# A reordering inside the first two blocks of the own stage of a linear-attention kernel, and of the ScalarE copies of its prefix stage

**Profiler page.** One profiled execution on the slowest core, in us unless ns is written; L12 is line 12 of the kernel. 1 busy time (PEld: TensorE's weight loads), 2 busy tenths in 40 slices (PEclk: granted clock), 3 DMA queues, 4 the chain that ended last, 5 costly groups with the idle time before them and its releaser, 6 DMA issues.

```text
span 507.8 us, 7321 instructions; the slowest of 8 cores (505.7 to 507.8 us)
## 1 busy us (share of the span) xinstructions
PE 452.0 (89%) x2380; PEld 218.0 (43%) x2380; DVE 304.6 (60%) x526; ACT 166.2 (33%) x182; POOL 105.5 (21%) x170
## 2 busy tenths in 40 slices
PE   6699998999976966967969697999999999998996
PEld 2464444444432322323434343444444444444553
DVE  2748554545545645646546473765766776676676
ACT  1785445253344222223141514113113212312141
POOL 1751102466670011010101111010010011101220
PEclk9599999999999888979989898999999999999999
DMA  7999425577844233130102020211221421121114
GB/s 234 206 222 193 127 85 107 121 172 182 186 149 127 78 124 102 66 124 28 56 2 83 1 83 1 84 43 41 85 72 53 124 85 25 58 84 43 43 41 167
DMA packets 15957, 49.59 MB, mean 98 GB/s; under 512 B 2202, under 2 KB 2202, under 8 KB 15920
## 3 DMA queue, kind: packets, MB, share of 16 engines
q1 hardware_dynamic: 9072, 31.51, 19.3%
q0 software_dynamic: 6272, 15.52, 15.0%
q10 hardware_dynamic: 576, 2.10, 1.3%
HBM read 47.32 MB, written 8.39 MB: 110 GB/s over the span
## 4 chain that ended last, share of the span: by engine, by line
PE 75%; DVE 8%; issue 6%; ACT 4%; POOL 3%; DMA 2%; DVEq 0%; ACTq 0%; POOLq 0%; SPq 0%
PE PS L345 46%; PE PS L472 11%; PE PS L492 10%; PE PS L318 4%; ACT lnc L769 2%; PE PS L337 2%; DVE bn L566 2%; DMA XT<-x_pre 2%; DVE bn L567 2%; POOL rs L899 1%; PE PS L454 1%; PE PS L329 1%; POOL nb L902 1%; ACT lnT L777 1%; DVE KP L719 1%
## 5 line engine op out<-in xcount | busy, mean ns | idle before, releaser
L345 PE MATMUL PS<-lnT,WV 128*128 128x512 bf16 x496 | 126.5, 406 | 0.0
L345 PE MATMUL PS<-lnT,WK 128*128 128x512 bf16 x496 | 115.6, 380 | 3.0 <-ACT lnT L777 3.0
L803 ACT ACTIVATE TH<-PS 128x512 f32<-128x512 f32 x32 | 19.1, 598 | 187.8 <-PE PS L345 187.8
L345 PEld LDWEIGHTS PS<-lnT,WV 128*128 128x128 bf16 x496 | 50.5, 104 | 60.3 <-issue 12.8
L345 PEld LDWEIGHTS PS<-lnT,WK 128*128 128x128 bf16 x496 | 47.8, 98 | 62.8 <-issue 6.9
L769 ACT ACTIVATE lnc<-XT,nb,rs 128x1024 bf16<-128x1024 f32 x27 | 33.5, 1240 | 97.0 <-POOL nb L902 97.0
L318 PE MATMUL PS<-ident_t,lnc 128*128 128x128 bf16 x256 | 23.8, 250 | 44.8 <-ACT lnc L769 40.1
L345 PE MATMUL PS<-lnT,WR 128*128 128x512 bf16 x256 | 62.2, 387 | 0.0
L472 PE MATMUL PS<-WO,yT 128*128 128x512 bf16 x256 | 57.9, 379 | 0.0
L492 PE MATMUL PS<-WF,ln2T 128*128 128x512 bf16 x256 | 57.7, 379 | 0.0
L719 DVE TENSOR_TENSOR KP<-KP,PS 128x512 f32<-128x512 f32 x32 | 22.0, 687 | 56.9 <-PE PS L345 56.7
(11 more groups left out here) (98 smaller groups left out, 431.5 us busy)
## 6 DMA issues: line engine op xcount, KB each, us to landing
XT<-x_own SPq DMA_DIRECT2D x18, 512.0 KB, 5.8
XR<-x_own SPq DMA_DIRECT2D x14, 512.0 KB, 3.9
out<-X SPq DMA_DIRECT2D x14, 512.0 KB, 2.7
XT<-x_pre SPq DMA_DIRECT2D x10, 512.0 KB, 8.6
X<-WfT POOLq DMA_DIRECT2D x8, 512.0 KB, 3.9
WK<-WkT POOLq DMA_DIRECT2D x8, 256.0 KB, 14.4
WV<-WvT POOLq DMA_DIRECT2D x8, 256.0 KB, 16.3
WR<-WrT POOLq DMA_DIRECT2D x8, 256.0 KB, 5.2
```

The costliest lines, as they stand in the source:

```text
L345: ins = e.matmul(psum, W[:, m * 1024 + kc * 128: m * 1024 + (kc + 1) * 128], lnT[:, o:o + 512], start=(kc == 0), stop=(kc == 7))
L803: e.activation(out=TH[i % 2][:], in_=bank(0), func=AF.Tanh, scale=0.5).then_inc(a_th, 1)
```

**Old kernel.**

| what | before |
|---|---|
| time, median of 3 runs (lowest to highest) | 510.08 us (509.37 to 510.1) |
| the profiled execution's own time | 509.65 us |
| its span on the slowest core | 507.8 us |
| busy: PE, DVE, ACT, POOL | 452.0, 304.6, 166.2, 105.5 us |
| first K product of own step 0, 8, 16 begins | 149.71, 228.27, 321.64 us |
| window 146 to 233 us: PE busy, DVE busy, granted clock | 65.75, 47.93 us, 0.86 |
| window 233 to 328 us: PE busy, DVE busy, granted clock | 78.84, 54.95 us, 0.93 |
| window 328 to 460 us: PE busy, DVE busy, granted clock | 132.00, 90.67 us, 1.00 |
| idle of PE ahead of the turns of chunks 24 to 31 | 4.33, 4.41, 4.41, 5.11, 3.69, 4.85, 3.81, 3.81 us |
| idle of PE ahead of own step 0 (for a ScalarE copy) | 2.99 us |
| idle of PE in prefix steps 7 and 8 | 0.56, 1.23, 1.10 us |

**Task.**

```python
# x: (4, 4096, 1024) f32
h = layernorm(x)
r = sigmoid(h @ Wr.T); k = h @ Wk.T; v = h @ Wv.T
dec = sigmoid(decay); scale = exp(t * log(dec))        # t: position in the sequence
state = cumsum(k * v / clip(scale, 1e-10), axis=time) * scale
x = x + rmsnorm(r * state, ln_w) @ Wo.T
W2 = W + up_aux @ (lora_up @ (lora_down @ down_aux))   # low rank: 1024x50, 50x4, 4x100, 100x1024
x = x + layernorm(x) @ W2.T + b
```

**Patch.** The turn of an own chunk moves from between K and V to between V and R. The statistics of chunks 24 to 31 move from the end of VectorE's even step to just behind its first operation. The low-rank pieces are spread one to a step over steps 0 to 9, the last one ahead of R in step 9; for that, two operands get buffers of their own. In the prefix stage ScalarE's copies of turned chunks go ahead of the decay and of the normalisation of the same step.

```diff
--- before.py
+++ after.py
@@ -99,8 +99,8 @@
 
         da = yT[0:100, 4096:5120]
         m1 = yT[0:4, 5120:6144]
-        uaT = yT[0:50, 6144:7168]
-        m2 = yT[0:50, 7168:8192]
+        uaT = sb("uaT_t", [50, D], BF16)
+        m2 = sb("m2_t", [50, D], BF16)
 
 
         d_cst = sem("d_cst")
@@ -514,20 +514,21 @@
 
                     e.wait_ge(a_ev, 23)
                 proj(bank(6), WK, m, 4 + b).then_inc(p_k, 1)
-                if own_chunk(i) is not None:
-                    turn(own_chunk(i))
                 if i >= 1:
                     e.wait_ge(v_uv, 16 + i)
                 proj(bank(7), WV, m, 4 + b).then_inc(p_v, 1)
+                if own_chunk(i) is not None:
+                    turn(own_chunk(i))
+                if i == 9:
+                    low_rank(9)
                 if b == 0:
                     e.wait_ge(d_wr[m], 16)
                 if i >= 1:
                     e.wait_ge(a_th, i)
                 proj(bank(0), WR, m, 4 + b).then_inc(p_r, 1)
-                if b == 0:
-                    for k in ((0,), (1,), (2,), (3,), (4,), (5,), (6, 7), (8, 9))[m]:
-                        low_rank(k)
-                elif m % 2 == 1:
+                if i < 9:
+                    low_rank(i)
+                if b >= 1 and m % 2 == 1:
                     g = (b - 1) * 4 + m // 2
                     if g >= 1:
                         turn_second(g - 1)
@@ -626,7 +627,7 @@
                 if k == 0:
                     e.tensor_copy(m1, bank(pair, 2)[0:4, :]).then_inc(v_m, 1)
                 elif k == 1:
-                    e.tensor_copy(m2, bank(pair, 2)[0:50, :]).then_inc(v_m, 1)
+                    e.tensor_copy(m2[:], bank(pair, 2)[0:50, :]).then_inc(v_m, 1)
                 else:
                     kc = k - 2
                     e.wait_ge(d_wf[kc % 2], 16 * (kc // 2 + 1))
@@ -711,6 +712,8 @@
                 e.wait_ge(a_e, 16 + i + 1)
                 e.scalar_tensor_tensor(kp_own(i), e_own(i), 1.0, bank(6),
                                        ALU.min, ALU.mult).then_inc(v_uk, 1)
+                if b <= 1 and m % 2 == 0:
+                    stats(24 + i // 2)
                 if i > done:
                     gate(done)
                     done += 1
@@ -727,11 +730,8 @@
                                      data0=dec[:, m:m + 1].to_broadcast([128, 512]),
                                      data1=kp_own(i), initial=carry[:, m:m + 1],
                                      op0=ALU.mult, op1=ALU.add).then_inc(v_st, 1)
-                if b == 0:
-                    for k in ((0,), (1,), (2,), (3,), (4,), (5,), (6, 7), (8, 9))[m]:
-                        low_rank(k)
-                if b <= 1 and m % 2 == 0:
-                    stats(24 + i // 2)
+                if i < 10:
+                    low_rank(i)
                 if b >= 1 and m % 2 == 1:
                     g = (b - 1) * 4 + m // 2
                     sum_squares(g)
@@ -853,14 +853,11 @@
             decay_prefix(0)
             decay_prefix(1)
             for n in range(NP):
-                if n == 8:
-                    evacuate(15)
-                normalise(8 + n)
+                for c in turns_of(n):
+                    evacuate(c)
                 if n + 2 < NP:
                     decay_prefix(n + 2)
-                if n != 8:
-                    for c in turns_of(n):
-                        evacuate(c)
+                normalise(8 + n)
             e.wait_ge(v_pro, 14)
             decay_own(0)
             decay_own(1)
@@ -954,7 +951,7 @@
             e.dma_start(out=ldT[:], in_=ldT_h).then_inc(d_lora, 16)
             e.dma_start(out=luT[:], in_=luT_h).then_inc(d_lora, 16)
             e.dma_start(out=da, in_=da_h).then_inc(d_lora, 16)
-            e.dma_start(out=uaT, in_=uaT_h).then_inc(d_lora, 16)
+            e.dma_start(out=uaT[:], in_=uaT_h).then_inc(d_lora, 16)
 
 
             e.wait_ge(a_ap, 8)
```

**Effect.** Change in run time: -10.3%.

| what | before | after |
|---|---|---|
| time, median | 510.09 us | 457.52 us (457.43 to 458.24, 4 runs) |
| ratio after to before, 95% interval | | 0.8967 (0.8942 to 0.8993) |
| the profiled execution's own time | 509.65 us | 457.43 us |
| its span on the slowest core | 507.8 us | 455.7 us |
| first K product of own step 0, 8, 16 | 149.71, 228.27, 321.64 us | 144.82, 193.73, 269.69 us |

The spans differ by 52.1 us. Of these, 4.89 lie ahead of own step 0, 29.65 in steps 0 to 7, 17.41 in steps 8 to 15, and 0.15 behind.

What follows compares the result with a forecast made beforehand. The prediction took the own stage's first two blocks as bound by the chain readying normalised chunks, not TensorE's work. Gains of 29.5 + 17 + 4.3 + 1.7 = 52.5 us, less 2, gave 459.5 us, range 453 to 470.

Steps and rivals of the forecast that it cites:

- What bounded the stage: Own steps 0 to 15: TensorE waits 40.1 us for normalised chunks, 34.4 of it in eight waits ahead of turns.
- The slow clock as part of the price: Behind long waits at the turns of chunks 24 to 31, TensorE's products run slowly, costing 14.8 us over eight turns.
- The way to the other side: Rival: load, not idling, lowers the clock, so some 120 us of work takes 240, kernel about 575 us; slower, chance 0.02.
- Steps 0 to 7: Block 0 of the own stage: shrinks from 78.6 us to about 49, with chunks normalised about 1 us ahead of turns.
- Steps 8 to 15: Block 1 of the own stage: shrinks from 93.4 us to about 76.5, with some idle time left in.
- three waits of 0.9: Block 1: TensorE idles 0.9 us at each of three turns, as ScalarE has a second normalisation ahead.
- wait of step 9: Own step 9: the squares wait 1.9 us for the last low-rank add.
- The prefix copies: Earlier copies remove 3.0 us ahead of own step 0, about 1.3 of slow products, perhaps 1.7 in prefix steps 7 and 8.
- The 1.3 us for slow products: Slow products that go with the 3.0 us wait ahead of own step 0; part of the 4.3 us term.
- The 2 us taken off for small new waits: Allowance of 2 us subtracted from the summed gain of 52.5 us for small new waits.

**Why the prediction was right.**

**What bounded the stage.** The prediction said that own steps 0 to 15 were bound by the chain that readies the next chunk (statistics, bias, normalisation) and not by TensorE's work. That is the main cause of the measured outcome: with the turn and the statistics put back together, and the rest of the change left in, the kernel took 507.09 us, 49.6 more than with the whole change, which is worth 52.6. (Some 2 to 3 of the 49.6, by an estimate, are low-rank pieces that stand in steps 8 and 9 there, where the kernel before had none: with them steps 8 to 15 took 97.12 us for 93.37. So the two places alone are worth about 47.) Put back singly, the statistics cost 27.0 us (484.54) and the turn 13.8 (471.36). The sum of the two is less than 49.6, since both act on one slack: the chunk's readiness moved forward, its use moved back, and only together does the first pass the second in every step of block 0. There the chunk of step 3 lay ready 1.3 us ahead of its turn, where about 1 was forecast.

**The slow clock as part of the price.** It said that TensorE runs slowly behind each long wait, and put 14.8 us on that. With real matmuls run inside the eight waits of the kernel before, and the same chain, it took 495.69 us for 509.93: 14.2 us, with a granted clock of 0.99 over own steps 0 to 15 for 0.89. So of the 47.1 us that these steps became shorter (171.93 to 124.87), some 14 are clock behind the eight waits, 31.1 are the waits themselves (34.4 to 3.3), and 1.7 are the slow products of step 0, behind the wait for the prefix copy. The three make 47. The Trainium skill's page "TensorE: Matmul & The Clock Gate", section "What's actually happening", says that the low clock is the resting state and that activity releases it. By that rule filling the waits must help, and the trace agrees.

**The way to the other side.** The strongest case against was that load, not idling, lowers the clock, for about 575 us. It did not happen: TensorE was busy for all 48.91 us of own steps 0 to 7 at a granted clock of 1.00, and for 180.84 of the 186.01 us from step 16 on, also at 1.00.

**Steps 0 to 7.** It forecast about 49 us, from TensorE's and VectorE's work per pair of steps, both near 12 us. Measured: 48.91. The 12 us put down for VectorE were too high: it was busy 41.24 us in the four pairs, 10.3 a pair, and idle for the other 7.67, so TensorE's own work alone set the length. With the low-rank pieces crowded into steps 6 and 7 again, TensorE waited once for VectorE, for 1.25 us, after VectorE had itself waited 2.10 us for a transfer of weights; the time was 457.98 us, not to be told from 457.52.

**Steps 8 to 15.** It forecast about 76.5 us with three waits of 0.9 and one of 1.9. Measured: 75.96, with waits of 1.16, 0.71 and 0.63 ahead of the turns. The reason given for the three, ScalarE's second normalisation ahead of the one needed, holds in steps 12 and 14, where ScalarE has no pause between the two; in step 10 it sat idle for 0.52 us more, for a GpSimd operation that took 1.28 us instead of 0.27 (below). The wait of step 9 for the last low-rank add was mis-sized: 1.9 forecast, 0.78 measured. That add ended at 206.64 us, TensorE's own work of the step at 205.99.

**The prefix copies.** It put 3.0 us on the wait ahead of step 0, 1.3 on the slow products behind it and 1.7 on steps 7 and 8. Own step 0 began 4.89 us sooner, against 4.7. With the old order put back the kernel took 465.20 us, 7.7 more (0.6 of it from start-up), with waits of 0.56, 1.22 and 2.99 us and a step 0 that was 1.7 us longer.

**A mistake in the sum.** The 1.3 us for slow products were counted twice. They lie inside own step 0, and the 78.6 us from which block 0 was to shrink already held them. Without them the terms make 29.5 + 17 + 3.0 + 1.7 = 51.2 us, against 52.1 between the two spans. The 2 us taken off for small new waits were not needed: the waits of steps 8 to 15 were already in the 76.5. The two slips partly cancelled by luck, and 459.5 us was forecast for 457.52.

**What to carry to other kernels.**

When an engine with no slack waits for a chain that runs over three others, look at where the chain's first link stands in its engine's order as well as at where the result is used: both ends act on one slack, so judge them together, as 13.8 and 27.0 us singly became 49.6 together. Price a wait on TensorE at its length plus what the clock takes behind it, here 34.4 plus 14 us. And before crediting a part of a combined change, put it back alone: the spread of the low-rank pieces, the longest part of the diff, was worth nothing that could be measured (457.98 for 457.52 us). The prices of the parts need not add up to that of the whole.

**What the hardware showed that was not expected.**

**Like waits, unlike clocks.** With the turn alone put back, two waits of 2.35 us gave a product of 2.82 us behind one and of 1.89 behind the other. With the statistics alone put back, one wait of 2.69 us was followed by a product of 3.55, another of the same length, ahead of the turn at 222.97, by one of 1.90. Only the longest were of one kind: behind every wait of 3.69 us or more in the kernel before, the products were slow, and behind none of 1.7 us or less in own steps 0 to 15 of any kernel here. So a wait's length alone did not tell whether the clock fell.

**A tiny GpSimd operation that lasts as long as VectorE's scan.** The bias of a chunk (128x1, two operands) usually takes GpSimd 0.26 us. The timeline of GpSimd, VectorE and ScalarE in the kernel after, own step 10:

```profile
215.20 0.27 POOL L914 TENSOR_SCALAR nb<-mv,rs 128x1 f32<-128x1 f32 x1 [0.17 <-POOL rs L911]
...
217.68 1.28 POOL L899 TENSOR_SCALAR nb<-mv,rs 128x1 f32<-128x1 f32 x1 [0.17 <-POOL rs L896]
217.69 1.28 DVE L729 TENSOR_TENSOR_SCAN STA<-dec,carry,KP 128x512 f32<-128x512 f32 x1 [0.17 <-DVE KP L722]
217.79 0.80 ACT L795 ACTIVATE ET<-iota,bown,lnd 128x512 f32<-128x512 f32 x1
...
219.11 1.24 ACT L769 ACTIVATE lnc<-XT,nb,rs 128x1024 bf16<-128x1024 f32 x1 [0.52 <-POOL nb L899]
```

It began with the scan and ended with it, 1.28 us for 0.27. ScalarE was through with its decay at 218.59 and then sat idle 0.52 us for it, so 0.5 us of the 1.16 that TensorE idles at the turn of step 11 stands on this link. In own steps 0, 12 and 14 the bias also began within 0.02 us of a scan and took 1.25 to 1.28 us, but ScalarE was busy then and nothing waited. With the statistics put back, the biases of steps 10, 12 and 14 did not begin with a scan but beside another VectorE operation, which also reads two operands from SBUF, and took 0.57 us. That the scan holds the bias up is read from these times; no run moved the bias alone. The Trainium skill's page "GPSIMD Engine Reference", section "1. Specifications", says that GpSimd shares its SBUF interfaces with VectorE and contends with VectorE instructions that have two SBUF inputs; the trace agrees with that, and this scan reads two.
